# Two graph layers on one core: batch 0's first masks read the staged adj, and adj's low part is transposed by itself

## The diff under test

Masks 0 to 3 of batch 0 read `adj_stage[n]` and not `adj_in`, and their four loads of 512 KB into `adj_in` are left out; the sum of the low parts (`SUM_LOW`), which writes into the stage, waits for those masks. The two transposes of an adj tile are issued at times of their own (`TURN_ADJ`, `TURN_ADJ_LO`), with semaphores of their own. The first Y waits for the high ones alone; the low ones are waited for inside the branch that uses them, and by VectorE before the first `yT_lo` write. All lists of slots for the head (the first batches and the preparation) are new.

```diff
-TURN_ADJ = [950, 979, 1008, 1042, 1205, 1234, 1268, 1293]
-TURN_H0 = [[...], [811, 837, 889, 1067, 1093, 1123, 1149, 1179]]
+TURN_ADJ = [770, 822, 940, 1042, 1300, 1313, 1325, 1342]
+TURN_ADJ_LO = [1078, 1116, 1129, 1167, 1355, 1414, 1440, 1456]
+TURN_H0 = [[...], [888, 953, 1090, 1141, 1180, 1206, 1236, 1270]]
-LOAD_STAGE = [80, 353, 597, 642, 975, 1004, 1033, 1038]
-SCALE_ADJ = [869, 1124]
-ADJ_LO = [936, 958, 984, 997, 1147, 1176, 1188, 1201]
+LOAD_STAGE = [142, 161, 378, 517, 870, 979, 1024, 1055]
+SCALE_ADJ = [743, 1143]
+ADJ_LO = [794, 922, 951, 1010, 1194, 1207, 1220, 1246]
 GT_LO (batch 0):
-              [363, 393, 400, 418, 513, 547, 565, 588],
+              [398, 414, 432, 476, 549, 579, 586, 638],
 GW (batch 0):
-           [596, 648, 700, 754, 830, 884, 936, 988],
+           [647, 698, 753, 804, 882, 934, 986, 1051],
 H1_LO (batch 0):
-              [1246, 1258, 1295, 1307, 1348, 1368, 1393, 1418],
+              [1284, 1296, 1333, 1358, 1391, 1403, 1428, 1455],
...
                 for n in tiles_at(TURN_ADJ, time):
+                    sp.wait_ge(adj_hi_ready, n + 1)
+                    sp.dma_start_transpose(adjT_hi[:, :, n * P:(n + 1) * P], adj_rows_hi[:, n % 4, :])\
+                        .then_inc(adj_hi_turned[n % 4], 16)
+                for n in tiles_at(TURN_ADJ_LO, time):
                     sp.wait_ge(adj_lo_ready, n + 1)
-                    for rows, turned in ((adj_rows_hi, adjT_hi), (adj_rows_lo, adjT_lo)):
-                        sp.dma_start_transpose(turned[:, :, n * P:(n + 1) * P], rows[:, n % 4, :])\
-                            .then_inc(adj_turned[n % 4], 16)
+                    sp.dma_start_transpose(adjT_lo[:, :, n * P:(n + 1) * P], adj_rows_lo[:, n % 4, :])\
+                        .then_inc(adj_lo_turned[n % 4], 16)
...
                 for n in tiles_at(LOAD_ADJ.of(b), time):
-                    at_least(sp, masked_ready, b.count(T, n + 1 - 2))
+                    if b.first and n < 4:
+
+                        continue
+                    if not b.first or n >= 6:
+                        at_least(sp, masked_ready, b.count(T, n + 1 - 2))
                     sp.dma_start(adj_in[:, n % 2, :], adj[n * P:(n + 1) * P, :]).then_inc(adj_loaded[n % 2], 16)
...
                 for n in tiles_at(SUM_LOW, time):
                     act.wait_ge(adj_lo_ready, n + 1)
+                    if n < 4:
+                        act.wait_ge(masked_ready, n + 1)
...
                 for n in tiles_at(YT_LO.of(b), time):
                     half, d = divmod(n, K)
+                    if b.first and n == 0:
+
+                        for turned in adj_lo_turned:
+                            dve.wait_ge(turned, 32)
...
                 for n in tiles_at(MASK.of(b), time):
                     own = probs_of(b, n)
-                    wait_apart(dve, (leaky_ready, b.count(T, n + 1)),
-                                    (adj_loaded[n % 2], b.count(64, 16 * (n // 2 + 1))))
-                    dve.tensor_tensor_reduce(own, own, adj_in[:, n % 2, :], 1.0, -HUGE, ALU.mult, ALU.max, top[:, n:n + 1])\
+                    staged = b.first and n < 4
+                    if staged:
+                        wait_apart(dve, (leaky_ready, n + 1), (stage_loaded[n], 16))
+                    else:
+                        wait_apart(dve, (leaky_ready, b.count(T, n + 1)),
+                                        (adj_loaded[n % 2], b.count(64, 16 * (n // 2 + 1) - 32)))
+                    dve.tensor_tensor_reduce(own, own, adj_stage[n] if staged else adj_in[:, n % 2, :], 1.0, -HUGE, ALU.mult, ALU.max, top[:, n:n + 1])\
                         .then_inc(masked_ready, 1)
...
                 pe.wait_ge(w_split, 2)
-                for turned in adj_turned:
-                    pe.wait_ge(turned, 64)
+                for turned in adj_hi_turned:
+                    pe.wait_ge(turned, 32)
                 pe.wait_ge(inexact_ready, 1)
...
                 if stop:
                     with pe.If(low[0] > 0):
+                        for turned in low_turned:
+                            pe.wait_ge(turned, 32)
                         for j in range(T):
                             pe.matmul(sums[d][:, :], h1_hi[:, j, cols], adjT_lo[:, j, rows], start=False, stop=False)
```

More of the change, by code:

```diff
@@ L56 @@
 LOAD_X = Times([2, 21, 122, 136, 138, 197, 247, 288],
[4 rows of a table removed]
[4 rows of a table added]
 STATS0 = Times([27, 38, 45, 57, 118, 209, 311, 334],
[4 rows of a table removed]
[4 rows of a table added]
 RSTD0 = Times([140, 419],
[L67 to L70, removed]
+              [138, 242],
+              [422, 975],
+              [1370, 1618],
+              [2411, 2725])
 SHIFT0 = Times([81, 383],
[L72 to L75, removed]
+               [154, 271],
+               [462, 996],
+               [1391, 1658],
+               [2421, 2734])
@@ L150 @@
                 at_end=([], [0, 8, 21, 27]))
 TURN = Times([601, 674, 745, 862, 1298, 1319, 1491, 1527],
[4 rows of a table removed]
[4 rows of a table added]
              at_end=([], [0, 3, 27, 61]))
 RECIP = Times([1543],
-              [792],
-              [1919],
-              [2857],
+              [848],
+              [1913],
+              [2895],
               at_end=([], [22]))
 ATT = Times([1048, 1100, 1152, 1204, 1756, 1807, 1859, 1911],
[4 rows of a table removed]
[4 rows of a table added]
             at_end=([], [0, 1, 193, 245, 297, 349]))
 GT_HI = Times([1081, 1176, 1177, 1213, 1825, 1930, 1948, 1960],
[4 rows of a table removed]
[4 rows of a table added]
@@ L197 @@
                  [],
-                 [1755, 1872, 1955, 2002, 2019, 2032, 2141, 2145],
-                 [2889, 2893, 2953, 2983, 3277, 3307, 3387, 3391],
+                 [1932, 2004, 2008, 2064, 2135, 2180, 2235, 2239],
+                 [2947, 3043, 3104, 3183, 3324, 3354, 3358, 3419],
                  at_end=([], [53, 91, 113, 126, 958, 1036, 1062, 1088]))
 ADD_X = Times([1676, 1685, 1687, 1716, 2005, 2013, 2051, 2074],
[3 rows of a table removed]
[3 rows of a table added]
               at_end=([], [137, 170, 273, 291, 478, 493, 519, 545]))
@@ L208 @@
 STATS1 = Times([1633, 1801, 1864, 1934, 2099, 2130, 2228, 2230],
[3 rows of a table removed]
[3 rows of a table added]
                at_end=([], [151, 271, 296, 304, 517, 543, 551, 559]))
 RSTD1 = Times([1718, 2176],
-              [1077, 1237],
-              [2188, 2366],
-              [3121, 3472],
+              [1132, 1259],
+              [2261, 2402],
+              [3242, 3489],
               at_end=([], [314, 568]))
 SHIFT1 = Times([1972, 2231],
-               [1094, 1278],
-               [2219, 2385],
-               [3150, 3482],
+               [1142, 1328],
+               [2274, 2412],
+               [3251, 3499],
@@ L222 @@
                at_end=([], [324, 578]))
 RELU1 = Times([1973, 2002, 2013, 2123, 2199, 2223, 2260, 2266],
-              [1122, 1229, 1262, 1275, 1319, 1337, 1361, 1393],
-              [2222, 2242, 2297, 2326, 2387, 2394, 2428, 2442],
-              [3153, 3271, 3308, 3386, 3485, 3499],
+              [1145, 1151, 1308, 1315, 1345, 1378, 1407, 1434],
+              [2277, 2322, 2336, 2387, 2415, 2433, 2463, 2471],
+              [3266, 3273, 3369, 3447, 3506, 3520],
               at_end=([3, 5], [326, 357, 384, 414, 581, 588, 614, 641]))
@@ L228 @@
 H1_HI = Times([2003, 2032, 2086, 2154, 2213, 2248, 2262, 2285],
-              [1236, 1247, 1282, 1293, 1332, 1346, 1370, 1401],
-              [2231, 2251, 2306, 2346, 2407, 2423, 2437, 2451],
-              [3223, 3315, 3320, 3403, 3494],
+              [1276, 1281, 1322, 1339, 1373, 1395, 1416, 1442],
+              [2286, 2331, 2345, 2409, 2439, 2452, 2478, 2483],
+              [3280, 3376, 3381, 3469, 3515],
               at_end=([2, 4, 7], [364, 391, 409, 423, 595, 621, 647, 653]))
 H1_LO = Times([1826, 1942, 2029, 2200, 2262, 2315, 2361, 2453],
-              [1246, 1258, 1295, 1307, 1348, 1368, 1393, 1418],
@@ L235 @@
-              [2268, 2313, 2325, 2353, 2414, 2430, 2444, 2458],
-              [3230, 3334, 3400, 3457],
+              [1284, 1296, 1333, 1358, 1391, 1403, 1428, 1455],
+              [2295, 2374, 2386, 2420, 2446, 2459, 2488, 2499],
+              [3301, 3396, 3407, 3498],
               at_end=([0, 1, 3, 4], [371, 398, 416, 441, 602, 628, 654, 666]))
 ADD_BIAS = Times([2037, 2522, 2590, 2604, 2680, 2682, 2764, 2885],
-                 [1269, 1318, 1335, 1539, 1600, 1655, 1668, 1703],
-                 [2375, 2616, 2773, 2878, 2907, 2994, 3255, 3280],
-                 [3308],
+                 [1307, 1320, 1379, 1495, 1605, 1707, 1720, 1795],
+                 [2348, 2555, 2567, 2670, 2683, 2998, 3251, 3288],
+                 [3432],
@@ L242 @@
                  at_end=([2, 5, 6, 7, 8, 9, 10], [428, 452, 465, 577, 678, 690, 703, 716]))
 Y = Times([2376, 2411, 2448, 2484, 2519, 2553, 2588, 2627],
-          [1431, 1448, 1465, 1483, 1500, 1534, 1573, 1608],
```

(89 more changed lines are left out.)

## The computation

```python
# layer 0
h = relu(layernorm(x))
hW = einsum('bnc,cf->bnf', h, W)
e = leaky_relu(s1[:, :, None] + s2[:, None, :], 0.2)    # s1 = hW @ a1, s2 = hW @ a2
att = softmax(e * adj[None], axis=2)
x = x + elu(einsum('bij,bjf->bif', att, hW) + beta * hW)
# layer 1
h = relu(layernorm(x))
x = x + einsum('bnd,do->bno', einsum('nm,bmd->bnd', adj, h), weight) + bias
```

## Baseline

| | |
|---|---|
| median of 3 runs | 1858.32 us |
| profiled execution, its own time | 1858.93 us |
| its span in the profile | 1857.1 us |
| TensorE busy | 1798.0 us (97%) |
| VectorE busy | 1448.2 us (78%) |
| ScalarE busy | 1048.7 us (56%) |
| GpSimd busy | 793.0 us (43%) |
| mean granted TensorE clock | 0.994 |
| adj_in loads | 128 of 512 KB, 4.0 us to landing |

### One profiled run, no edit

How to read it: one execution, slowest core, us unless ns; L and a number is a source line. 1 busy time by engine, 2 the same in 40 slices (tenths; PEclk the granted TensorE clock), 3 DMA queues, 4 the chain that set the end, 5 groups by cost and what they waited for, 6 DMA issues and landing times.

```text
span 1857.1 us, 26217 instructions
## 1 busy us (share of the span) xinstructions
PE 1798.0 (97%) x8331; PEld 820.8 (44%) x8331; DVE 1448.2 (78%) x2461; ACT 1048.7 (56%) x1600; POOL 793.0 (43%) x648
## 2 busy tenths in 40 slices
PE   4887999999999999999999999999999999999999
PEld 1333444444444444444444444444444444444444
DVE  7988978887877878887887878877887787877342
ACT  5876664655646556564655646456564555646231
POOL 2255254543536434263443535435253543536141
PEclk9998999999999999999999999999999999999999
DMA  6987944646355462654646364462653546354301
GB/s 207 219 174 169 236 113 114 159 103 166 107 142 136 122 182 64 160 148 107 160 110 157 110 145 131 122 182 59 163 149 108 160 101 166 108 146 120 76 23 46
DMA packets 379635, 249.33 MB, mean 134 GB/s; under 512 B 313040, under 2 KB 313040, under 8 KB 379472
## 3 DMA queue, kind: packets, MB, share of 16 engines
q1 hardware_dynamic: 379472, 247.27, 52.0%
HBM read 138.15 MB, written 33.55 MB: 92 GB/s over the span
## 4 chain that ended last, share of the span: by engine, by line
PE 89%; SPq 2%; DVE 2%; issue 1%; ACT 1%; POOL 1%; DMA 0%; POOLq 0%; DVEq 0%; ACTq 0%
PE sums L1054 65%; PE sums L1060 12%; PE sums L1066 12%; SPq L598 1%; SPq L630 1%; PE s_rows L1024 1%; DVE elu L935 0%; DVE stats_of L1006 0%; DVE rows_lo L953 0%; POOL h_lo L691 0%; DVE elu L937 0%; DVE stats_of L985 0%; POOL x L684 0%; DMA adjT_lo<-yT_lo 0%; DVE shift L878 0%
## 5 line engine op out<-in xcount | busy, mean ns | idle before, releaser
L1054 PE MATMUL sums<-PT,h_hi 128*128 128x512 f16 x1792 | 533.0, 379 | 0.0
L1054 PE MATMUL sums<-PT,h_lo 128*128 128x512 f16 x896 | 339.6, 379 | 0.0
L703 POOL TENSOR_TENSOR h_lo<-h,h_hi 128x512 f16<-128x512 f32 x128 | 166.5, 1302 | 398.6 <-ACT h_hi L812 398.6
L684 POOL TENSOR_TENSOR x<-x,elu 128x512 f32<-128x512 f32 x124 | 166.1, 1345 | 362.0 <-DVE elu L937 189.6
L1054 PEld LDWEIGHTS sums<-PT,h_hi 128*128 128x128 f16 x1792 | 175.2, 98 | 211.6 <-issue 1.1
L1060 PE MATMUL sums<-adjT_hi,h_hi 128*128 128x512 f16 x1024 | 244.1, 380 | 11.3 <-issue 10.3
L1066 PE MATMUL sums<-adjT_hi,h_lo 128*128 128x512 f16 x1024 | 243.9, 380 | 0.0
L691 POOL TENSOR_TENSOR h_lo<-h,h_hi 128x512 f16<-128x512 f32 x128 | 168.7, 1320 | 115.9 <-ACT h_hi L797 115.9
L1054 PE MATMUL sums<-w_hi,yT_hi 128*128 128x512 f16 x512 | 194.0, 379 | 0.0
L1054 PE MATMUL sums<-w_lo,yT_hi 128*128 128x512 f16 x512 | 194.0, 379 | 0.0
L1054 PE MATMUL sums<-w_hi,yT_lo 128*128 128x512 f16 x512 | 194.0, 379 | 0.0
(11 more groups left out here) (131 smaller groups left out, 2909.6 us busy)
## 6 DMA issues: line engine op xcount, KB each, us to landing
adj_in<-in_adj_dram SPq DMA_DIRECT2D x128, 512.0 KB, 4.0
x<-in_x_dram SPq DMA_DIRECT2D x124, 256.0 KB, 3.2
out_dram<-x SPq DMA_DIRECT2D x124, 256.0 KB, 2.5
x_in<-in_x_dram SPq DMA_DIRECT2D x120, 256.0 KB, 3.5
h_hi<-in_adj_dram SPq DMA_DIRECT2D x4, 512.0 KB, 4.8
PT<-rows_hi SPq DMA_TRANSPOSE x128, 3.5
PT<-rows_lo SPq DMA_TRANSPOSE x128, 3.3
h_lo<-in_adj_dram SPq DMA_DIRECT2D x4, 512.0 KB, 5.2
```

The lines of the kernel that those rows point to most:

```text
L684: pool.tensor_tensor(x1_of(b, n), x1_of(b, n), elu[:, n % 2, :], ALU.add).then_inc(x1_ready, 1)
L703: pool.tensor_tensor(h0_lo[:, b.parity, n, :], h0_of(b, n), h0_hi[:, b.parity, n, :], ALU.subtract)\
L1054: last = pe.matmul(bank, stationary, moving, start=(j == 0), stop=(j == len(pairs) - 1))
```

## Forecast, written ahead of the run

The sync queue's adj transposes were taken to limit the head, and Y's start the end. Up to 7.4 us of a 10.3 us wait, less h1 and VectorE delays, left about 4 us net: 1854.3 us, range 1849 to 1861 us.

## Timing with the edit

The edit cost 0.61% of the run time.

The kernel after takes 1869.2 us, the median of six runs, against 1858.15 us before in the same comparison: a ratio of 1.0061, 95% interval 1.0049 to 1.0072. It is slower, and outside the range that was forecast.

What follows compares the result with a forecast made beforehand.

Steps and rivals of the forecast that it cites:

- the prediction's sum: Wait before batch 0's first Y: up to 7.4 of 10.3 us could go, less h1 and VectorE delays, about 4 us net.
- the low transposes come out of Y's wait, worth up to 7.4 us, about 4 us net: Sync queue before Y: last high transpose issued at 139.9 us, against 147.30 us for the last low one.
- The four loads of adj that go: Sync queue: dropping four 512 KB loads eases it where transposes took 3.37 us instead of 1.31 us.
- the products that want all of h1: Second half of Y's products: wanted h1 at 158.2 us, so this path alone gives at most some 6.5 us.
- TensorE hardly idles from 160 us on, so the end moves with Y: From about 160 us to the end: the end moves with batch 0's Y start; only the head counts.
- The rival named in the prediction: Head: earlier adj split delays GW, h1, batch 1's transposes; Y some 5 us later, 1863 us; chance of slower 0.18.

## Looking back

### Why the prediction was wrong

The forecast was 1854.3 us, with a range of 1849 to 1861 us; measured were 1869.2 us.

**The main cause is one instruction, which the prediction's sum left out.** The sum went through adj's transposes, h1 and a late GW as what Y waits for, and not through what the new order puts ahead of Y on TensorE itself. In the new order of TensorE, the first spread of batch 2 (a small transpose of a column that VectorE computes) stands ahead of batch 0's first Y. VectorE finished that column only at 152.8 us, so TensorE stood still for 11.0 us, where it had stood still for 10.3 us over the transposes of adj. One wait was taken out and another took its place. With this instruction alone put back behind Y, the changed kernel took 1862.18 us, a ratio to before of 1.0019 where the whole change has 1.0061, and Y started at 147.4 us and not at 154.1 us. With the instruction alone put ahead of Y in the kernel before, that kernel took 1866.04 us, a ratio of 1.0032. Both numbers stood in the new lists of slots: the spread in slot 1462, Y in slot 1468. The Trainium skill says on "TensorE: Matmul & The Clock Gate", section "Step-by-step: what each phase is for", that only weight loads are pulled ahead and matmuls stay in program order. This trace agrees: Y's last input from the sync queue and the flag were ready by about 146 us, and no product of Y ran before the spread at 152.83 us.

**The step "the low transposes come out of Y's wait, worth up to 7.4 us, about 4 us net" was right in kind.** It counted the transposes ahead of the last high one at their measured 6.06 us. With adj's transposes split alone in the kernel before, Y started 4.3 us earlier (147.1 us against 151.4 us). What is missing to 7.4 us is the issue of the last two high transposes, which took 6.0 us together where the sum had them at 2.55 us: the slow issue that a low one had shown (3.37 us) was now theirs. In the whole change the last high one was issued at 140.2 us, as forecast (139.9 us), but took 2.95 us. With the spread put back behind Y, Y started 4.0 us earlier (147.4 us). There VectorE wrote the flag (which says whether adj has a low part) only by 145.9 us (142.6 us before), and TensorE loaded it at 146.4 us, so the flag may have been the last to come; no run separates it from the transposes. That the 4 us net come near these numbers is luck: they were reached by other deductions, and they were to arrive at the end, which they did not.

Two smaller readings of the prediction are wrong and decided nothing. The four loads of adj that go were said to ease the queue near the slow transposes; in the kernel before they were issued at 35.4, 36.5, 47.4 and 50.4 us, far from the transposes at 134 to 149 us. Reading the masks from the stage was not run alone, so its own worth is not known. And the products that want all of h1 began at 159.8 us in the kernel before and not at 158.2 us, so that path allowed some 8 us and not 6.5 us.

**The step "TensorE hardly idles from 160 us on, so the end moves with Y" failed.** It was true of the kernel before, but two inputs came only just in time there. One is batch 1's h1: its last low part ended at 263.5 us, and batch 1's Y started at 264.2 us, so this Y could gain only 0.7 us unless h1 came earlier too. The other is batch 2's softmax rows: their last transpose was issued by 240.3 us, and the products that need them started at 243.5 us without a wait. With the transposes split alone, Y's 4.3 us were 2.7 us at the first OUT, 1.7 us at batch 1's Y and about 2 us at the end (ratio 0.9988, 0.9979 to 0.9998); a wait of 0.78 us for those rows had appeared, and h1 was ready 0.15 us ahead of batch 1's Y. In the whole change the wait for the rows is 4.0 us, at a place where there was none, and TensorE's granted clock is 0.83 in the ten microseconds from 250 us (1.00 before).

**What remains with the spread put back behind Y, 0.19%, is only partly explained.** There batch 1's Y starts 1.7 us later than in the kernel before (265.9 us), although batch 0's Y starts 4.0 us earlier. TensorE waits 3.4 us for batch 2's rows: it comes to them earlier, and they come no earlier than before (last transpose issued by 241.0 us, 240.3 us before). The order of the sync queue sets when they come: from 219.7 to 241 us it issued nearly without a gap, four pairs of transposes with eight loads and stores among them. The Trainium skill, "Perfetto Trace Analysis", section "What \"DMA-bound\" means", counts an issuing engine's track that is solid with transfers among the forms of being bound by DMA. For these rows the trace agrees: moving six of those transfers back issued the last pair 3.1 us earlier and removed TensorE's wait. The kernel did not gain from it, it took 1866.51 us, a ratio of 1.005. Batch 1's Y then waited 5.2 us for h1, whose last low parts GpSimd began at the same moment with the transfers moved and without (262.96 and 262.97 us). So h1 of batch 1 holds this Y at about 266 us either way, 2.3 us later than it was ready in the kernel before (265.8 against 263.5 us). Why h1 is later in the new order stays open. Issuing the other spreads earlier, and ScalarE's rows ahead of an exponential, left the wait for the rows above 3.0 us.

**The rival named in the prediction, that the earlier split of adj pushes GW and h1 back and Y starts 5 us late (1863 us), had the side right and the cause wrong.** Y started 2.8 us late. GW did start 4.2 us later, because TensorE waited 9.9 us and not 4.1 us for VectorE there; but VectorE wrote its first low part of adj at 81.3 us, when GW had been running for 14 us. What came late was the last `GT_LO` (the low part of the product that GW uses), issued at 66.0 us and not at 61.8 us, behind dot products and scores in VectorE's new order; that place in the order the prediction had named too. Nor did the late GW make Y late. TensorE was through with all that stands in front of Y and the spread at 141.8 us against 141.1 us, since it waited less in between; and with GW just as late (67.25 us) and the spread behind Y, Y started 4.0 us earlier than before.

### What to carry to other kernels

When the order of an engine is written out by hand or by a planner, a diff of slots is read by neighbours: for each instruction that the critical stage must pass, ask what it waits for, even if it is a half-microsecond transpose for another batch. Before booking a gain at one wait, look for the next things that are only just in time behind it (here batch 1's h1, with 0.7 us to spare, and batch 2's rows), since they cap what reaches the end. And where an experiment removes a wait and another one appears, compare when the producer of the new wait ran in both runs: if it ran at the same time, the edit did not delay it, and the wait that was removed had only stood in front of it.

### What the runs showed of the hardware that was not expected

The issue of a transpose on the sync queue is not a fixed cost. The same 256 KB transposes of adj took 1.24 us each in some places and 3.0 us each (6.01 us for two) from 137.7 us on in the run with adj's transposes split alone. The DMA engines' busy share over ten microseconds does not tell the two apart: it was 1.03 over 140 to 150 us in that run, where the four low ones that followed took 1.3 us each, and 1.13 in the kernel before, where one transpose took 3.37 us and the next two 1.31 us. Which transpose is slow depends on when it is issued, not on what it moves: the low ones were slow in the kernel before, the high ones in that run. What makes one slow was not found.

TensorE's load of the flag's value stands in front of Y: Y's first product started about 1.0 us after that load began (at 150.4 us in the kernel before, 153.1 us in the kernel after, 146.4 us with the spread behind Y).

A wait of a few microseconds also shows in TensorE's clock. Behind the 11.0 us of idling the granted clock was 0.53 over 150 to 160 us, near the 1.2 GHz level (0.78 before, behind 10.3 us), and the first four products of Y took 1.87 us, where four later ones took 1.03 us. From Y's start to the first OUT it took 30.2 us (184.36 - 154.13), against 29.3 us before. Behind the wait of 5.2 us at batch 1's Y, in the run with six transfers moved back, the first sixteen products took 6.2 us where they took 3.5 us without it: such a wait costs more than its own length.
